# Issuing the P V matmuls of two attention units together

**Trace summary.** The page is one execution under the profiler, slowest core; times in us unless marked ns, Lnnn a source line. Parts: engine busy times, 40 slices in busy tenths (PEclk is TensorE's granted clock), DMA queues, the critical chain, the costliest instruction groups (busy, mean ns, idle before and its releaser), DMA issues.

```text
span 837.6 us, 13305 instructions
## 1 busy us (share of the span) xinstructions
PE 798.4 (95%) x4712; PEld 570.7 (68%) x4712; DVE 566.8 (68%) x1354; ACT 517.4 (62%) x938; POOL 187.3 (22%) x204
## 2 busy tenths in 40 slices
PE   5599999999999999999999999999998999999996
PEld 2366667777777777777677777667766676666664
DVE  4455776576477557648756764876597878898874
ACT  2377686677757757776876767687355544444442
POOL 1000100010010001001001100012144457766665
PEclk9699999999999999999999999999999999999998
DMA  4806005004201500420140044000000000000000
GB/s 128 254 4 148 1 20 134 1 1 100 65 1 27 127 1 4 102 51 26 34 118 2 1 103 125 1 14 1 13 1 1 1 25 26 26 0 26 14 14 25
DMA packets 19714, 36.97 MB, mean 44 GB/s; under 512 B 3040, under 2 KB 3616, under 8 KB 19520
## 3 DMA queue, kind: packets, MB, share of 16 engines
q1 hardware_dynamic: 19648, 36.12, 16.6%
HBM read 8.85 MB, written 2.10 MB: 13 GB/s over the span
## 4 chain that ended last, share of the span: by engine, by line
PE 81%; DVE 11%; issue 3%; ACT 3%; DMA 1%; POOL 1%; SPq 0%; POOLq 0%; DVEq 0%; ACTq 0%
PE ob L321 15%; PE tb L310 15%; PE sc L299 13%; PE sc L441 8%; PE mcb L375 7%; PE mcb L369 5%; PE mcb L357 4%; PE mab L341 3%; DVE pt L899 2%; PE mab L345 1%; PE tb L466 1%; PE ob L479 1%; PE ob L482 1%; PE ob L480 1%; DVE score L838 1%
## 5 line engine op out<-in xcount | busy, mean ns | idle before, releaser
L700 DVE TENSOR_REDUCE nmax<-sc 128x1 f32<-128x1024 f32 x128 | 156.6, 1224 | 135.5 <-PE sc L299 135.0
L538 ACT COPY pt<-tb 128x512 f32<-128x512 f32 x256 | 151.1, 590 | 142.7 <-PE tb L310 142.0
L310 PE MATMUL tb<-ident,prob 128*128 128x128 f32 x1024 | 161.0, 280 | 5.1 <-ACT pt L538 4.2
L299 PE MATMUL sc<-kst,qst 128*128 128x512 f32 x512 | 152.4, 420 | 9.4 <-DMA qst<-parts 9.4
L310 PEld LDWEIGHTS tb<-ident,prob 128*128 128x128 f32 x1024 | 115.8, 141 | 60.5 <-issue 37.8
L545 ACT ACTIVATE prob<-sc,nmax 128x1024 f32<-128x1024 f32 x128 | 145.0, 1132 | 8.5 <-DVE nmax L700 8.5
L321 PE MATMUL ob<-pt,v 128*64 128x256 f32 x1024 | 138.1, 391 | 1.2 <-ACT att L551 0.4
L1139 POOL TENSOR_SCALAR ve<-mv 128x4 f32<-128x4 f32 x48 | 15.1, 314 | 524.1 <-DVE mv L710 340.9
L299 PEld LDWEIGHTS sc<-kst,qst 128*128 128x128 f32 x512 | 88.4, 193 | 21.1 <-DMA qst<-parts 9.6
L321 PEld LDWEIGHTS ob<-pt,v 128*64 128x64 f32 x1024 | 62.9, 136 | 41.0 <-issue 22.5
L441 PE MATMUL sc<-kst,qst 128*128 128x512 f32 x256 | 86.8, 420 | 0.0
(11 more groups left out here) (139 smaller groups left out, 1109.7 us busy)
## 6 DMA issues: line engine op xcount, KB each, us to landing
qst<-parts SPq DMA_DIRECT2D x64, 256.0 KB, 4.2
kst<-parts SPq DMA_DIRECT2D x64, 128.0 KB, 2.3
xn<-x_in SPq DMA_DIRECT2D x8, 256.0 KB, 2.9
out<-pt SPq DMA_DIRECT2D x8, 256.0 KB, 2.0
x<-x_in SPq DMA_DIRECT2D x3, 512.0 KB, 6.2
cw<-c_w SPq DMA_DIRECT2D x2, 515.0 KB, 5.2
tab<-tables SPq DMA_DIRECT2D x1, 1024.0 KB, 6.8
tab<-moe_w SPq DMA_DIRECT2D x2, 512.0 KB, 5.5
```

Of the source, the lines that this page charges most:

```text
L299: last = nc.tensor.matmul(sc[h][:, kh * HALF:(kh + 1) * HALF], qst[par][h][:, low, qt * P:(qt + 1) * P], kst[par][h][:, kh * HALF:(kh + 1) ...
L310: last = nc.tensor.transpose(tb[:, i * P:(i + 1) * P], prob[h][:, kt * P:(kt + 1) * P], ident[:])
L538: nc.scalar.copy(pt[q % 2][:, h, 4 * fill:4 * fill + 4, (qt % 2) * P:(qt % 2 + 1) * P], tb[:].rearrange("p (k c) -> p k c", c=P)).then_inc ...
L700: nc.vector.tensor_reduce(nmax[:, u % 4:u % 4 + 1], sc[h][:], AX.X, ALU.max, negate=True).then_inc(max_done, 1)
```

**Old kernel.**

| | before |
|---|---|
| median of 3 runs | 841.14 us (838.16 to 842.43) |
| span of the profiled execution | 837.6 us |
| TensorE matmul, busy | 798.4 us (95%) |
| TensorE weight load, busy | 570.7 us (68%) |
| VectorE, busy | 566.8 us (68%) |
| ScalarE, busy | 517.4 us (62%) |
| GpSimd, busy | 187.3 us (22%) |
| mean granted TensorE clock | 0.987 of full speed |
| P V matmuls, first to last start | 48.9 to 595.8 us |

**Reference program.**

```python
probs = jax.nn.softmax(jnp.einsum('bqhd,bkhd->bhqk', q, k), axis=-1)
att = jnp.einsum('bhqk,bkhd->bqhd', probs, v).reshape(b_, s_, h_)
x = x + att @ wo
...
for i in range(ln1_g.shape[0]):
    x = _layer(x, sinu, ...)
```

**Modification.** A constant `BURST` is 2. The P V part `r` is no longer issued behind every unit; behind an odd unit the parts of that unit and of the one before are issued one after the other, and behind an even unit none is. The number of matmuls, their operands and their order among themselves stay as they are.

```diff
+BURST = 2
...
                     transpose_probs(n, u, 1)
-                    if u >= 4:
-                        attend(n, par, u // 4 - 1, u % 4)
-                    elif has_c:
-                        attend(n - 1, 1 - par, QUARTERS - 1, u)
+                    for r in range(u % 4 - BURST + 1, u % 4 + 1) if u % BURST == BURST - 1 else ():
+                        if u >= 4:
+                            attend(n, par, u // 4 - 1, r)
+                        elif has_c:
+                            attend(n - 1, 1 - par, QUARTERS - 1, r)
                     for item in items[len(early):]:
                         stage_c(n - 1, *item)
```

**After the run.** Slower: a run takes 3.8% more time than it did.

The changed kernel takes 871.05 us (median of 4 runs, 869.95 to 873.79) against 839.81 us before in the runs beside it: a ratio of 1.0378, with a 95% interval of 1.035 to 1.0406. It is slower by about 31 us. The span of the profiled execution is 868.1 us, against 837.6 us.

What follows compares the result with a forecast made beforehand. The prediction took TensorE to bound the trunk: about 30 us lost in 48 pairs of units less 5 us saved in 14 make 25 us slower, so 866 us, with a range of 853 to 876.

Steps and rivals of the forecast that it cites:

- moving the P V matmuls out of an even unit gives back almost nothing: Even units, between transposes: without P V matmuls TensorE still waits for the tb copy; 0.02 us back at worst, about 0.2 otherwise.
- eight further matmuls in the odd unit add 0.80 us: Odd units: each further P V matmul adds about 0.10 us of TensorE time, so eight more add an estimated 0.80 us.
- A pair of units without other cover for the copy: Even and odd unit with nothing else between the transposes: loses 0.6 to 0.8 us; 48 pairs, about 30 us.
- the 14 pairs whose even unit issues a further item behind the P V matmuls: Pairs at u = 4 and 10: an MLP item hides the copy, each pair saves about 0.3 us, 5 us in all.
- The 0.3 us itself: P V matmuls of a pair: the cost of starting a second burst, saved where the copy is hidden, about 0.3 us.
- The sum: Over all pairs of units: about 30 us lost in 48 pairs, 5 us saved in 14, net 25 us slower.
- The other way out: Even units: other waits or work hide the copy, all 62 pairs save 0.3 us, 19 us, 822 us; faster by over 0.5%: 0.05.

**Why the prediction was right, and where it was off.**

The main cause: a unit, one tile of 128 queries of one head, ends with transposes of its probabilities and the next one begins with transposes into the same PSUM bank, `tb`. The copy that empties the bank, which ScalarE makes, was hidden behind the P V matmuls that stood between them. Taken out of every second unit (the even ones of a block of 16), they left TensorE waiting for the copy 54 times more, 42.5 us; issuing them together, sixteen behind each odd unit, gave back 13.7 us of P V time, and the kernel became about 31 us slower (839.81 to 871.05 us).

That moving the P V matmuls out of an even unit gives back almost nothing was right. Predicted were 0.02 to 0.2 us; the trace shows 0.18 us in an MLP unit (1.55 to 1.37 us from transposes to transposes) and 0.01 us in the third unit of a block (1.59 to 1.58 us). With the even units' P V left out altogether, 63 us of TensorE's work less, the kernel before lost only 21 us. And with that copy halved, 0.21 us shorter, the changed kernel's waits fell by 10.4 us over 49 such units and its time by about 11 us, while the same cut took 2.4 us off the kernel before, and 0.5 us between runs at the same granted clock.

The Trainium skill, in "Perfetto Trace Analysis", section "Matmuls", asks that independent matmul groups rotate through different PSUM banks so that the copy out of one runs under the next group's matmuls. The trace agrees on the reason: in the kernel before, the copy out of `tb` from 315.66 to 316.25 us ran under matmuls into another bank, `ob`, and with nothing issued into another bank TensorE stood idle for 0.77 us.

That eight further matmuls in the odd unit add 0.80 us was a little low: a burst of sixteen takes 1.95 us and one of eight 1.08 us, so they add 0.87 us. A pair of units without other cover for the copy was to lose 0.6 to 0.8 us; it loses 0.64 to 0.66 us in five of the six such pairs of a block, and 0.86 us in the pair of the third and fourth unit, where TensorE waits 0.98 us and not 0.77.

One step failed: that in the 14 pairs whose even unit issues a further item behind the P V matmuls (the fifth and the eleventh unit of seven blocks, u = 4 and 10), that item hides the copy and the pair saves about 0.3 us. At u = 10, where the item is the second matrix product of the MLP (3.74 us), the pair does save 0.34 us. At u = 4 it loses 0.32 us: the item there is an output projection, not one of the MLP as the prediction has it, and takes 1.13 us, and ScalarE, with the second copy of the normalised activations, the copy of the attention and the exponential to do first, ends the copy of `tb` so late that 0.50 us of wait remain. Seven pairs that are off by 0.6 us make 4.3 us.

The 0.3 us itself was right in part by luck. It was the cost of starting a second burst, and two bursts of eight take 2.16 us where one of sixteen takes 1.95: 0.21 us. By the starts in the timeline, the P V matmuls of the pair at u = 10 take 0.14 us less; the other 0.20 us are gained in the rest of the even unit's stretch from transposes to transposes (4.21 to 4.01 us).

The sum was rounded, too. By its own terms, 48 pairs at 0.6 to 0.8 us are 29 to 38 us, of which it took 30, and 14 pairs at 0.3 us are 4.2 us, of which it made 5: about 29 us slower where it says 25. By the pairs in the timelines, the 48 lose 33 us, and what the 14 lose and gain cancels. Runs of the two kernels at the same mean granted clock, 0.989 of full speed, differ by that much (838.0 to 838.5 us before, 870.9 to 871.2 us after); the 31 us of the medians hold some of the clock of the other runs.

The other way out, that work or other waits would hide the copy in the even units and leave only the gain of starting fewer bursts, didn't come about, but its mechanism is real in part. At the 0.22 us measured it would have been worth 14 us in 62 pairs and not the 19 us predicted. With an item of the projection or MLP moved behind the transposes of the even units, the changed kernel took 850.41 us; with the same move and no bursts the kernel took 845.87 us. The bursts then cost 4.5 us instead of 31. They still lost, since 20 us of waits remained that the move didn't cover.

That bursts save TensorE time is shown (138.1 to 124.4 us for the same 1024 matmul instructions). The cause of the saving wasn't tested. The Trainium skill, in "TensorEngine Tiling (Array Packing)", section "Key Properties", says that a change of tiling mode drains TensorE. No run here isolates such a drain; the rows show only that two bursts of eight take 2.16 us and one of sixteen 1.95 us.

**What to carry to other kernels.**

Before grouping matmuls that stand between a bank's fill and its next use, read what else ends in that gap: here 1.0 us of matmuls covered a copy and its latency of about the same length, so moving them bought 0.01 to 0.18 us where they left and cost 0.87 us where they went. A kernel that shows 95% of busy time on an engine need not be bound by that engine's work alone: here the same work in another order uncovered 42 us of waits, and 63 us of work left out shortened the kernel by 21 us. And a cover counts only if its own inputs are ready and if the engine that makes the copy is free: an item that looks long enough on one engine has to be checked against the other's queue.

**What was not expected of the hardware.**

Joining two groups of eight 128 x 256 matmul instructions into one saved 0.22 us of TensorE's busy time for each pair, less than the 0.3 us estimated from their durations. And moving the bursts from behind the odd units to behind the even ones, which uncovers the copy less often (54 waits and 40.3 us instead of 60 and 46.7), made the kernel 5 us slower, mainly since 14 waits for VectorE of up to 0.7 us, 9.5 us in all, came up in the freed places.
